# Attention rows of a block scaled together before the turn back, in a macaron transformer layer

## The diff under test

`attention_rows` only turns the squares (now L925), into `o_turned`, of which there is one for each half c, with room for the four units of a block. The item `yT` becomes `block_rows`: one reciprocal over all 64 sums per partition (L934), one product over 512 elements (L935) with its operands read in the order row, group, head, and then the turning back (L939). `y_sb` is a single buffer now. In the planner's table the DVE step `sel` goes from 1.3 to 0.75 and `yT` from 0.75 to 1.9.

```diff
-            "ln3a": 2.0, "ffn3": .8, "mT": .3, "sel": 1.3, "yT": .75, "max": 1.1}
+            "ln3a": 2.0, "ffn3": .8, "mT": .3, "sel": .75, "yT": 1.9, "max": 1.1}
...
-        y_sb = [sb(f"y_sb{j}", [P, NT * 2, 32]) for j in range(BLOCKS)]
...
-        rec = sb("rec", [P, NT * 2])
-        o_turned = sb("o_turned", [P, NT * 2, 32])
+        rec = sb("rec", [P, GROUPS, NT * 2])
+        y_sb = sb("y_sb", [P, NT * 2, 32])
+        o_turned = twice("o_turned", [P, GROUPS, NT * 2, 32])
...
-                v.transpose(o_turned[:, :, :].rearrange("p n c -> p (n c)"), o_sb[n % 2][:, :]).then_inc(o_seen, 1)
-                dve.wait_ge(o_seen, n + 1)
-                linked(v.reciprocal(rec[:, :], o_turned[:, :, HD]))
-                linked(v.tensor_tensor(y_sb[2 * (u // GROUPS) + c][:, :, HD * g:HD * (g + 1)], o_turned[:, :, 0:HD],
-                                       rec[:, :].unsqueeze(2).broadcast_to([P, NT * 2, HD]), ALU.mult))
+                if g == 0:
+                    assert u // GROUPS == turned_back[c]
+                v.transpose(o_turned[c][:, g, :, :].rearrange("p n c -> p (n c)"), o_sb[n % 2][:, :]).then_inc(o_seen, 1)
+
+            def block_rows(j):
+                o = o_turned[j % 2]
+                turned_back[j % 2] += 1
+                dve.wait_ge(o_seen, CHUNKS.index((GROUPS * (j // 2) + GROUPS - 1, j % 2)) + 1)
+                linked(v.reciprocal(rec[:, :, :], o[:, :, :, HD]))
+                linked(v.tensor_tensor(y_sb[:, :, :].rearrange("p n (g d) -> p n g d", g=GROUPS),
+                                       o[:, :, :, 0:HD].rearrange("p g n d -> p n g d"),
+                                       rec[:, :, :].rearrange("p g n -> p n g").unsqueeze(3)
+                                       .broadcast_to([P, NT * 2, GROUPS, HD]), ALU.mult))
+                v.transpose(yT[:, :], y_sb[:, :, :].rearrange("p n c -> p (n c)")).then_inc(yT_ready, 1)
...
                 if name == "yT":
-                    v.transpose(yT[:, :], y_sb[j][:, :, :].rearrange("p n c -> p (n c)")).then_inc(yT_ready, 1)
+                    block_rows(j)
```

More of the change, by code:

```diff
@@ L922, in attention_rows @@
                 dve.wait_ge(o_taken, n + 1)
-                v.transpose(o_turned[:, :, :].rearrange("p n c -> p (n c)"), o_sb[n % 2][:, :]).then_inc(o_seen, 1)
-                dve.wait_ge(o_seen, n + 1)
-                linked(v.reciprocal(rec[:, :], o_turned[:, :, HD]))
-                linked(v.tensor_tensor(y_sb[2 * (u // GROUPS) + c][:, :, HD * g:HD * (g + 1)], o_turned[:, :, 0:HD],
-                                       rec[:, :].unsqueeze(2).broadcast_to([P, NT * 2, HD]), ALU.mult))
+                if g == 0:
+                    assert u // GROUPS == turned_back[c]
+                v.transpose(o_turned[c][:, g, :, :].rearrange("p n c -> p (n c)"), o_sb[n % 2][:, :]).then_inc(o_seen, 1)
+            turned_back = [0, 0]
+            def block_rows(j):
[8 more added lines that the diff above has]
+                v.transpose(yT[:, :], y_sb[:, :, :].rearrange("p n c -> p (n c)")).then_inc(yT_ready, 1)
             def do(name, j):
```

## What the kernel has to compute

```
x = x + 0.5 * ffn(layernorm(x))       # fft, sparse complex weight, inverse fft: one 128x128 matrix
x = x + attention(layernorm(x))
x = x + 0.5 * ffn(layernorm(x))

latent = x @ Wc_down                             # 128 -> 64
q  = (latent @ Wq_up).reshape(B, T, 16, 8)       # 16 heads of 8
kv = latent @ Wkv_up;  k, v = kv[..., :8], kv[..., 8:]      # shared by all heads
att = softmax(causal(q @ k.T / sqrt(8)))
y = (att @ v).reshape(B, T, 128) @ Wc_proj
```

## Where the time went without the edit

| | us |
|---|---|
| median of 3 runs | 639.36 |
| lowest, highest | 635.91, 642.02 |
| the profiled execution | 643.32 |
| its span (first to last instruction) | 641.2 |
| mean granted PE clock, share of full | 0.949 |
| busy: PE, DVE, ACT, POOL | 604.1, 501.0, 382.5, 89.7 |

### One profiled run, no edit

One profiled execution on the slowest core, in us unless ns is written; L12 is line 12 of the kernel. 1 busy time (PEld: TensorE's weight loads), 2 busy tenths in 40 slices (PEclk: granted clock), 3 DMA queues, 4 the chain that ended last, 5 costly groups with the idle time before them and its releaser, 6 DMA issues.

```text
span 641.2 us, 13530 instructions
## 1 busy us (share of the span) xinstructions
PE 604.1 (94%) x5249; PEld 336.3 (52%) x5249; DVE 501.0 (78%) x1306; ACT 382.5 (60%) x834; POOL 89.7 (14%) x311
## 2 busy tenths in 40 slices
PE   7687999999999999989999699999999999999897
PEld 6563755645454556544455365545454645453347
DVE  4662999998999989884999569999988989887113
ACT  2324146576777676744776367676766776676651
POOL 4111111200011304200011212300002020001100
PEclk8777999999999999995999879999999999999789
DMA  5011210011010110011010100001010100000000
GB/s 173 7 39 65 81 37 1 4 62 41 1 39 2 40 42 3 19 62 40 2 40 1 40 26 17 3 29 68 25 38 4 55 1 19 3 2 2 18 1 17
DMA packets 16978, 18.68 MB, mean 29 GB/s; under 512 B 2427, under 2 KB 14555, under 8 KB 16915
## 3 DMA queue, kind: packets, MB, share of 16 engines
q1 hardware_dynamic: 16243, 17.47, 8.1%
q10 hardware_dynamic: 672, 0.36, 0.2%
HBM read 11.90 MB, written 5.24 MB: 27 GB/s over the span
## 4 chain that ended last, share of the span: by engine, by line
PE 78%; ACT 7%; DVE 7%; DMA 4%; issue 2%; SPq 1%; POOL 0%; ACTq 0%; DVEq 0%
PE o_ps L764 21%; PE s1p L714 19%; PE st L738 18%; ACT probs L858 5%; PE st L742 4%; PE misc L644 4%; PE s1p L717 4%; PE st L750 3%; DMA q_sb<-mT 3%; DVE mx_pair L1015 2%; DVE mx L1015 1%; ACT z L840 1%; PE misc L639 1%; DMA wkv<-in_w_kv 1%; PE misc L674 1%
## 5 line engine op out<-in xcount | busy, mean ns | idle before, releaser
L858 ACT ACTIVATE probs<-st 128x512 f32<-128x512 f32 (+2 forms) x640 | 308.7, 564 | 164.1 <-PE st L742 105.8
L1015 DVE TENSOR_REDUCE mx_pair<-s1p 128x1 f32<-128x512 f32 (+3 forms) x432 | 261.5, 663 | 47.7 <-PE s1p L714 34.3
L738 PE MATMUL st<-q_sb,k_sb 75*128 75x512 bf16 (+3 forms) x768 | 221.7, 336 | 14.6 <-DMA q_sb<-mT 9.4
L714 PE MATMUL s1p<-k_sb,q_sb 72*128 72x512 bf16 (+3 forms) x768 | 223.2, 337 | 6.0 <-issue 3.4
L764 PE MATMUL o_ps<-probs,v_sb 128*32 128x512 f32 (+3 forms) x1536 | 151.5, 514 | 0.0
L738 PEld LDWEIGHTS st<-q_sb,k_sb 75*128 75x128 bf16 x768 | 75.8, 100 | 89.3 <-ACT probs L858 35.0
L714 PEld LDWEIGHTS s1p<-k_sb,q_sb 72*128 72x128 bf16 x768 | 74.8, 101 | 90.9 <-DVE mx_pair L1015 34.2
L1015 DVE TENSOR_REDUCE mx<-s1p 128x2 f32<-128x256 f32 (+2 forms) x192 | 104.3, 594 | 13.2 <-PE s1p L717 11.8
L742 PE MATMUL st<-causal,ident 128*128 128x128 bf16 x512 | 103.6, 226 | 0.0
L717 PE MATMUL s1p<-ident,causal 128*128 128x128 bf16 x512 | 101.2, 224 | 0.0
L764 PEld LDWEIGHTS o_ps<-probs,v_sb 128*32 128x32 f32 x1536 | 41.1, 112 | 71.1 <-issue 63.0
(11 more groups left out here) (115 smaller groups left out, 362.5 us busy)
## 6 DMA issues: line engine op xcount, KB each, us to landing
q_sb<-q_parts_dram SPq DMA_DIRECT2D x31, 288.0 KB
q_parts_dram<-q_parts SPq DMA_DIRECT2D x24, 128.0 KB
x_sb<-in_x SPq DMA_DIRECT2D x8, 256.0 KB, 4.8
out<-out_sb SPq DMA_DIRECT2D x8, 256.0 KB, 2.3
q_sb<-mT SPq DMA_DIRECT2D x14, 24.0 KB
const<-in_consts SPq DMA_DIRECT2D x1, 320.0 KB, 5.0
q_sb<-q_parts SPq DMA_DIRECT2D x5, 32.0 KB
q_sb<-q_parts ACTq DMA_DIRECT2D x4, 32.0 KB
```

The costliest lines, as they stand in the source:

```text
L714: last = mm(ps[:, e * width:(e + 1) * width], queries[:, h0 + e, at:at + P], k_sb[0:ROWS, b, lo:lo + width], start=True, stop=not diagonal)
L738: last = mm(ps[:, e * w:(e + 1) * w], k_sb[0:ROWS_MAX, b, P * ki:P * ki + P], q_sb[0:ROWS_MAX, slot, c, h0 + e, first:BLK], start=True, st ...
L858: nc.scalar.activation(probs[:, s % PROBS, h0:h0 + per, 0:w], st[n % 3][:, 0:per * w].rearrange("p (e w) -> p e w", e=per), ACT.Exp, scale ...
L1015: v.tensor_reduce(dst, s1p[n % 3][:, 0:heads * width].rearrange("p (e w) -> p e w", e=heads), axis=AX.X, op=ALU.max).then_inc(s1_free, 1)
```

## On the chip

Faster: a run takes 3.7% less time than it did.

| | before | changed |
|---|---|---|
| median of the runs compared, us (4 each) | 640.22 | 616.12 |
| lowest, highest | 635.91, 642.02 | 615.17, 617.06 |
| the profiled execution, its span | 643.32, 641.2 | 615.98, 613.9 |

The ratio is 0.9633, with a 95% interval of 0.9581 to 0.9685: 24 us less. The forecast was 616, with a range of 606 to 630.

What follows compares the result with a forecast made beforehand. PE was taken to set the pace, DVE close behind, apart from two stops. 643.3 - 21 (stops) - 4 (DVE relief) + 0.7 (last block) = 619.0 profiled, 615 from the median; 616 was taken, range 606 to 630.

Steps and rivals of the forecast that it cites:

- the two stops: At 272 to 304 and 352 to 384 us, PE waits for maxima DMAs issued behind query loads; removal worth 21 us.
- rival 2: Stops not caused by the SP order, maxima late anyway, for instance by DRAM traffic; 636 us, no change; chance 0.06.
- The half clock: PE's granted clock averages 0.79 over each 32 us stretch with a stop, a loss of 6.7 us besides the wait.
- small transfers standing behind large ones: On SP, maxima DMAs issued behind 288 KB query loads land after 8.54 and 8.25 us, against within 2.71 us without.
- The relief of DVE: Per-chunk reciprocals and products replaced by one of each per block; DVE gets 11.3 us less to do, between 10.0 and 15.3.
- Of it 4 us on the path: Part of DVE's relief that shortens the time, where PE's weight loads wait for DVE; 4 us, ends 0 and 15.
- The last block, +0.7: Behind the last transposition the longer reciprocal and product stand unhidden on the path; 0.7 us added.
- Rival 1: One stop from late maxima remains or arises in the redrawn plan; 627 us; chance 0.12.
- Rival 3: DVE set the pace, so all of its 11 to 15 us relief counts; 606 us; chance 0.06.
- Rival 4: Longer block step on DVE delays the maxima before seven of eight turnings back; slower, four stops give 659 us; chance 0.06.
- the 590 that the forecast named: Sign of being right: PE's granted clock stays 1.00 from 70 to 590 us.

Runs made afterwards that it cites:

- e3_maxima_first: Kernel before, plan and work unchanged, but on SP the maxima of units 6 and 8 moved ahead of the loads of units 8 and 11; 621.09 us, ratio 0.9693.
- e7_work_no_stops: Changed kernel with the old planner table and the maxima of units 6 and 8 moved ahead of the loads on SP; 622.26 us, ratio 0.9721.
- e1_order_only: Kernel before with only the planner table's new numbers (sel 0.75, yT 1.9), old DVE work; 622.87 us, ratio 0.9714.
- e11_no_filling: Changed kernel with old table and the two maxima moved ahead, less 48 filling matmuls planned between 224 and 352 us; 625.94 us, ratio 0.9729.
- e4_loads_first: Changed kernel, but on SP the loads of units 8 and 11 put back ahead of the maxima of units 6 and 8; 643.63 us, ratio 1.0045.

## Review

### Why the prediction was right, point by point

The mechanism was right where most of the time lies, in the two stops. That 616.12 fell on 616 is luck: the stops were worth 1.4 us less than taken, everything else 1.7 us more, and the median of before from which the sum started moved from 639.4 to 640.2 with a fourth run.

**The two stops, 21 us: right.** The two moves alone brought 19.6 us, and the work alone left the stops and the time in place, so rival 2 falls. The half clock as a part of it was right too: with the wait filled, 9.6 of the 19.6 came back. What was read only in part is the cause: "small transfers standing behind large ones" holds, but what makes the large one slow is the way it is issued, at about three engines' share of the DMA.

**The relief of DVE.** The new DVE rows by line and shape (busy, mean ns of one | idle before):

```profile
L925 DVE STREAM_TRANSPOSE o_turned<-o_sb 128x512 f32<-128x512 f32 x32 | 22.5, 702 | 18.2 <-ACT o_sb L867 18.2
L935 DVE TENSOR_TENSOR y_sb<-o_turned,rec 128x512 f32<-128x512 f32 x8 | 5.5, 692 | 0.3
L934 DVE RECIPROCAL rec<-o_turned 128x64 f32<-128x64 f32 x8 | 4.3, 541 | 0.0
```

The reciprocal of 64 took 0.541 us, inside the bounds 0.254 to 0.59 and near the end taken; the product 0.692 (taken 0.684). The timeline of DVE at one block step:

```profile
193.41 0.70 DVE L925 STREAM_TRANSPOSE o_turned<-o_sb 128x512 f32<-128x512 f32 x1
194.04 1.58 DVE L1027 TENSOR_REDUCE mx_pair<-s1p 128x1 f32<-128x384 f32 x3
195.54 0.53 DVE L934 RECIPROCAL rec<-o_turned 128x64 f32<-128x64 f32 x1
...
197.47 3.64 DVE L1027 TENSOR_REDUCE mx_pair<-s1p 128x1 f32<-128x512 f32 x6
```

A chunk takes 0.63 us from its start to the next one's (1.35 in the earlier trace rows), so 0.72 go per chunk, 32 x 0.72 = 23.0 us; the block step takes 1.93 from start to start, of which 1.3 are new (1.93 less the 0.63 of a transposition that was there before), 10.4 us in eight blocks. The relief is 23.0 - 10.4 = 12.6 us, a little over the 11.3 taken. That the links do cost something is borne out by the 0.63, since a linked operation would start behind the 0.70. The Trainium skill ("VectorE: DVE Perf Modes", "The DRAIN you can't avoid") says that a semaphore costs nothing extra, as the next operation waits for the empty pipe in any case, and this trace differs. The same section of the Trainium skill says that a next operation which is not held starts earlier, and the 0.63 agrees; the prediction told only the first.

**Of it 4 us on the path: the size came out near, the reason was wrong.** From 621.09 (no stops, old work, old order) to 616.12 are 5.0 us, and the sum had 4 - 0.7 = 3.3. But I had counted the relief wherever weight loads wait for DVE, whatever the order. The runs say that the work gives nothing in the old order (622.26 against 621.09) and that the new order over the old work makes DVE late (46.2 us of waits). It pays only where the plan reckons with it: work and table together. The profiled executions say the same where their clock is 1.00. From the second chunk's transposition to the sixteenth's the old order takes 233.3 us with the old work (`e3_maxima_first`) and 233.5 with the new (`e7_work_no_stops`). From the second's to the thirty-first's the new order takes 467.2 with the old work (`e1_order_only`) and 461.4 with the new, the old order with the new work 466.9. In the changed kernel and, behind it, in `e7_work_no_stops`:

```profile
114.34 0.70 DVE L925 STREAM_TRANSPOSE o_turned<-o_sb 128x512 f32<-128x512 f32 x1
...
575.72 0.71 DVE L925 STREAM_TRANSPOSE o_turned<-o_sb 128x512 f32<-128x512 f32 x1 [8.11 <-ACT o_sb L867]
```

```profile
114.12 0.70 DVE L932 STREAM_TRANSPOSE o_turned<-o_sb 128x512 f32<-128x512 f32 x1
...
581.04 0.71 DVE L932 STREAM_TRANSPOSE o_turned<-o_sb 128x512 f32<-128x512 f32 x1 [9.92 <-ACT o_sb L874]
```

So the changed kernel is 5.5 us faster up to there. It gives 2.5 of them back in the last blocks, which take it 38.2 us from there to the end against 35.7; its clock is 0.89 from 576 to 592 us, against 1.00, which is 0.11 x 16 = 1.8 us of that.

The medians also hold a clock that falls in some executions of the old order. Stretches of `e3_maxima_first` and, behind it, of the profiled run of `e7_work_no_stops`:

```profile
350.00:366.00 16.00, 15.66 (x102) 8.48 (x100) 11.13 (x24) 11.40 (x27) 2.58 (x3) 0.79 0.17 63
```

```profile
350.00:366.00 16.00, 15.48 (x132) 9.07 (x131) 13.91 (x32) 13.75 (x33) 2.38 (x2) 1.00 0.16 58
```

In the old order without stops the clock can still fall there, 0.21 x 16 = 3.4 us; the changed kernel has 1.00 from 352 to 384. In `e3_maxima_first` it is 0.50 from 354 to 360 us, though PE waits for no maxima and is busy for 3.65 of the 4 us before, so what made it fall there stays open. The runs of `e7_work_no_stops` fit: two of six took 618.6 and 618.7 us at a mean clock of 0.981, the other four 621.6 to 623.4 at 0.972 to 0.975, though a mean does not say where it fell. All four runs of the changed kernel lie between 0.975 and 0.980. What in the new order lets the lighter work count stays open: the filling matmuls were a candidate, and `e11_no_filling` does not bear it out.

**The last block, +0.7: right.** The chain at the end, of the changed kernel and of the one before:

```profile
596.09 0.57 DVE rec L934
...
596.68 0.70 DVE y_sb L935
```

```profile
624.10 0.26 DVE rec L925
...
624.38 0.30 DVE y_sb L926
```

0.31 + 0.40 = 0.71 us more, on the path.

**The other rivals.** Rival 1 (one stop remains) did not come; `e4_loads_first` shows that it hung on those two places. Rival 3 (DVE the pace, 606) falls since of the 12.6 us of relief the old order turned none into time and the new order 6.8 (622.87 to 616.12). Rival 4 (the block step delays the maxima): seven block steps, and no wait for `mT`; unit 6's had 4.68 us from issue to use. The clock stayed 1.00 to 576 us, then 0.89 from 576 to 592, shortly ahead of the 590 that the forecast named.

### What to carry to other kernels

Where a duration in a planner's table changes, read first what moves on the DMA queue: here 20 of 24 us came from two transfers that changed places, not from the work that was taken away. A small transfer that is late behind a large one is a reason to look at how many DMA engines the large one uses (the DMA share while PE waits) before its place or its queue is changed. A stop of PE is priced with the clock that follows it: here the half clock cost as much as the wait.

### What was not expected of the hardware

- A queue of its own did not help a DMA of 24 KB past loads of 288 KB that were under way: 10.84 and 8.12 us instead of 8.54 and 8.25, at a mean DMA share of 0.19 to 0.20.
- DMAs of 96 KB moved 180 to 221 GB/s in single microseconds where those of 288 KB, with their broadcast of three, moved 80.
- The clock fell to 0.50 in the old order without stops, too (`e3_maxima_first`, from 354 us), with PE busy for 3.65 of the 4 us before.
- An order that holds the same two transfers next to each other is harmless with 9.87 us between their issues and costs some 10 us with 2.8.
